# Five of eight masks of the softmax moved from TensorE to VectorE, and four normalisations from VectorE to ScalarE

## The edit

The key tile and head group that a T tile belongs to is called its slot (8 per graph, four T tiles each). In slots 1, 3, 4, 5 and 7 the identity matmul is left out; after the exponential VectorE sets the barred entries of the slot's four tiles to zero in one 128x2048 instruction, and V waits for that one. The huge number becomes a power of two, so that adding it back gives exact zeros. Four of the six normalisations of a graph (two of mid, two of late) are applied on ScalarE as scale and bias; VectorE computes the bias -mean*rstd in one 128x4 instruction. For the last graph they stay on VectorE. The orders of all engines are written anew: among others V.6 and V.7 of a graph move behind the first S tiles of the next one, and preparation of the next graph's mask is spread out. In the prologue, the loads of two graphs' adjacency and two memsets wait for other events, and the fillers that keep TensorE busy differ in number.

```diff
-NEVER = -1e30
+NEVER = -2.0 ** 100
+MASKED = (1, 3, 4, 5, 7)
+SCALAR_NORMS = {'mid': (2, 3), 'late': (0, 1)}
...
 # TensorE, T
-                    nc.tensor.matmul(bank_of(g, "T", n)[:, :], k_pack[:, h, kt * P:(kt + 1) * P], q_pack[:, h, :],
-                                     start=True, stop=False)
-                    nc.tensor.matmul(bank_of(g, "T", n)[:, :], ident16[:, :], barred[p][:, kt, :], start=False,
-                                     stop=True).then_inc(shifted, 1)
+                    if slot in MASKED:
+                        nc.tensor.matmul(bank_of(g, "T", n)[:, :], k_pack[:, h, kt * P:(kt + 1) * P], q_pack[:, h, :],
+                                         start=True, stop=True).then_inc(shifted, 1)
+                    else:
...
 # TensorE, V
-                    pe.wait_ge(exped, g * SCORE_TILES + GROUP * (n + 1))
+                    if n in MASKED:
+                        pe.wait_ge(masked, g * len(MASKED) + (MASKED.index(n) + 1))
+                    else:
+                        pe.wait_ge(exped, g * SCORE_TILES + GROUP * (n + 1))
...
 # ScalarE
+                if what == "apply" and g < GRAPHS - 1:
+                    src, dst = SOURCE[role], RESULT[role][n]
+                    act.wait_ge(offset_ready[role],
+                                len(SCALAR_NORMS[role]) * g + SCALAR_NORMS[role].index(n) + 1)
+                    for t in range(TILES):
+                        last = nc.scalar.activation(dst[:, t, :], src[:, t, :], ACT.Identity,
+                                                    bias=offset[role][:, t:t + 1], scale=rstd[role][:, t:t + 1])
+                    last.then_inc(normed[role], 1)
...
 # VectorE
+                if what == "mask":
+                    kt = n % TILES
+                    dve.wait_ge(exped, g * SCORE_TILES + GROUP * (n + 1))
+                    nc.vector.scalar_tensor_tensor(
+                        probs[n % 4][:, :, :], barred[p][:, kt:kt + 1, :].broadcast_to((P, GROUP, NODES)), -NEVER,
+                        probs[n % 4][:, :, :], ALU.add, ALU.min).then_inc(masked, 1)
...
+                if what == "offset" and g < GRAPHS - 1:
+                    dve.wait_ge(rstd_ready[role], g * per + (k + 1))
+                    nc.vector.scalar_tensor_tensor(offset[role][:, :].rearrange("p (t o) -> p t o", o=1),
+                                                   moments[role][:, :, 0:1], -1.0,
+                                                   rstd[role][:, :].rearrange("p (t o) -> p t o", o=1),
+                                                   ALU.mult, ALU.mult).then_inc(offset_ready[role], 1)
-                if what == "apply":
+                if what == "apply" or (what == "offset" and g == GRAPHS - 1):
...
 # GpSimd, prologue
+                    elif g == 1:
+                        pool.wait_ge(scored, 8)
                     elif g < 4:
-                        pool.wait_ge(scored, (8, 32, 40)[g - 1])
+                        pool.wait_ge(shifted, (20, 32)[g - 2])
...
+            pool.wait_ge(dve_consts, 2)
+            pool.wait_ge(gat_a_ready, 2)
```

More of the change, by code:

```diff
@@ L125 @@
[L125 to L129, removed]
@@ L200 @@
 ACT_ORDER = order("""
-    next.proj.0@0 mid.z.0@2 mid.ff1.0@2 mid.ff1.1@2 next.proj.1@0 mid.ff1.2@2 mid.ff1.3@2 late.high.0@3 attn.M.0@1
-    next.proj.2@0 late.degree.0@3 attn.T.0@1 attn.T.1@1 late.y3.0@3 late.near.0@3 attn.T.2@1 attn.T.3@1 attn.T.4@1
-    attn.T.5@1 late.elu.0@3 attn.T.6@1 late.part.0@3 late.h1.0@3 attn.T.7@1 attn.T.8@1 attn.T.9@1 mid.y1.0@2
-    attn.T.10@1 late.part.1@3 mid.h.0@2 mid.leaky.0@2 attn.T.11@1 mid.h.1@2 mid.leaky.1@2 mid.leaky.2@2 mid.leaky.3@2
-    mid.gat_top.0@2 late.near.1@3 attn.T.12@1 attn.T.13@1 mid.gat_exp.0@2 mid.gat_exp.1@2 mid.gat_exp.2@2
@@ L206 @@
-    mid.gat_exp.3@2 attn.M.1@1 attn.T.14@1 attn.T.15@1 late.elu.1@3 mid.gat_turn.0@2 mid.gat_turn.1@2 attn.C.0@1
-    mid.gat_turn.2@2 mid.gat_turn.3@2 attn.T.16@1 attn.T.17@1 attn.T.18@1 attn.T.19@1 attn.T.20@1 attn.T.21@1
-    attn.T.22@1 attn.T.23@1 attn.T.24@1 attn.T.25@1 attn.T.26@1 attn.T.27@1 attn.T.28@1 attn.T.29@1 attn.T.30@1
-    attn.T.31@1 mid.high.0@2 mid.C.1 late.agg.0 mid.back.0 late.agg.1 late.agg.2 late.agg.3
+    late.degree.0@3 attn.T.0@1 attn.T.1@1 late.y3.0@3 late.near.0@3 next.proj.2@0 attn.T.2@1 attn.T.3@1 attn.T.4@1
@@ new lines @@
+    late.elu.0@3 attn.T.5@1 attn.T.6@1 attn.T.7@1 late.part.0@3 late.h1.0@3 mid.apply.2@2 attn.T.8@1 attn.T.9@1
+    mid.y1.0@2 attn.T.10@1 attn.T.11@1 late.part.1@3 mid.h.0@2 mid.leaky.0@2 attn.T.12@1 mid.h.1@2 mid.leaky.1@2
+    mid.leaky.2@2 mid.leaky.3@2 mid.gat_top.0@2 late.near.1@3 mid.gat_exp.0@2 attn.T.13@1 mid.gat_exp.1@2 attn.M.1@1
+    mid.gat_exp.2@2 mid.gat_exp.3@2 attn.T.14@1 attn.T.15@1 mid.gat_turn.0@2 mid.gat_turn.1@2 attn.T.16@1 attn.T.17@1
+    late.elu.1@3 mid.gat_turn.2@2 mid.gat_turn.3@2 attn.T.18@1 attn.T.19@1 attn.T.20@1 attn.T.21@1 attn.T.22@1
@@ L210 @@
+    attn.T.23@1 attn.T.24@1 attn.C.0@1 attn.T.25@1 attn.T.26@1 attn.T.27@1 attn.T.28@1 attn.T.29@1 attn.T.30@1
+    attn.T.31@1 mid.apply.3@2 mid.high.0@2 mid.C.1 late.agg.0 late.apply.1@3 next.proj.0 mid.back.0 late.agg.1
+    late.agg.2 late.agg.3 next.proj.1 mid.z.0 mid.ff1.0 mid.ff1.1 mid.ff1.2 attn.M.0 mid.ff1.3 late.apply.0
+    late.high.0
 """)
 ACT_RAMP = order("""
-    next.proj.0@1 next.proj.1@1 attn.M.0@0 attn.T.0@0 attn.T.1@0 attn.T.2@0 next.proj.2@1 attn.T.3@0 attn.T.4@0
-    attn.T.5@0 attn.T.6@0 attn.T.7@0 attn.T.8@0 attn.T.9@0 attn.T.10@0 attn.T.11@0 attn.T.12@0 attn.T.13@0 attn.T.14@0
@@ new lines @@
+    attn.T.5@0 attn.T.6@0 attn.T.7@0 attn.T.8@0 attn.T.9@0 attn.T.10@0 attn.T.11@0 attn.T.12@0 attn.T.13@0 attn.M.1@0
+    attn.T.14@0 attn.T.15@0 attn.T.16@0 attn.T.17@0 attn.T.18@0 attn.T.19@0 attn.T.20@0 attn.T.21@0 attn.T.22@0
+    attn.C.0@0 attn.T.23@0 attn.T.24@0 attn.T.25@0 attn.T.26@0 attn.T.27@0 attn.T.28@0 attn.T.29@0 attn.T.30@0
+    attn.T.31@0 mid.C.1@0 mid.back.0@0 next.proj.0@2 next.proj.1@2 mid.z.0@0 mid.ff1.0@0 mid.ff1.1@0 mid.ff1.2@0
+    mid.ff1.3@0 attn.M.0@1 attn.T.0@1 attn.T.1@1 attn.T.2@1 attn.T.3@1 attn.T.4@1 attn.T.5@1 next.proj.2@2 attn.T.6@1
@@ L224 @@
+    attn.T.29@1 attn.T.30@1 attn.T.31@1 mid.apply.3@0 mid.high.0@0 mid.C.1@1 next.proj.0@3 late.agg.0@0 mid.back.0@1
+    next.proj.1@3 late.agg.1@0 late.agg.2@0 late.agg.3@0 mid.z.0@1 mid.ff1.0@1 mid.ff1.1@1 mid.ff1.2@1 mid.ff1.3@1
+    attn.M.0@2 late.apply.0@0 late.high.0@0
 """)
 ACT_DRAIN = order("""
-    next.proj.0@15 mid.z.0@13 next.proj.1@15 mid.ff1.0@13 mid.ff1.1@13 mid.ff1.2@13 mid.ff1.3@13 attn.M.0@14
-    late.degree.0@12 next.proj.2@15 late.high.0@12 attn.T.0@14 attn.T.1@14 late.y3.0@12 late.near.0@12 attn.T.2@14
@@ L228 @@
-    attn.T.3@14 attn.T.4@14 late.elu.0@12 attn.T.5@14 attn.T.6@14 late.part.0@12 late.h1.0@12 attn.T.7@14 attn.T.8@14
-    attn.T.9@14 mid.y1.0@13 late.part.1@12 attn.T.10@14 mid.h.0@13 mid.leaky.0@13 mid.leaky.1@13 mid.h.1@13
-    attn.T.11@14 mid.leaky.2@13 mid.leaky.3@13 mid.gat_top.0@13 late.near.1@12 attn.T.12@14 attn.T.13@14
-    mid.gat_exp.0@13 mid.gat_exp.1@13 mid.gat_exp.2@13 mid.gat_exp.3@13 attn.M.1@14 attn.T.14@14 attn.T.15@14
-    mid.gat_turn.0@13 late.elu.1@12 mid.gat_turn.1@13 attn.C.0@14 mid.gat_turn.2@13 mid.gat_turn.3@13 attn.T.16@14
@@ L233 @@
-    attn.T.17@14 attn.T.18@14 attn.T.19@14 attn.T.20@14 attn.T.21@14 attn.T.22@14 attn.T.23@14 attn.T.24@14
-    attn.T.25@14 attn.T.26@14 attn.T.27@14 attn.T.28@14 attn.T.29@14 attn.T.30@14 attn.T.31@14 mid.high.0@13
-    mid.C.1@14 late.agg.0@13 late.agg.1@13 mid.back.0@14 late.agg.2@13 late.agg.3@13 mid.z.0@14 mid.ff1.0@14
-    mid.ff1.1@14 mid.ff1.2@14 mid.ff1.3@14 attn.M.0@15 late.degree.0@13 late.high.0@13 attn.T.0@15 attn.T.1@15
-    late.y3.0@13 late.near.0@13 attn.T.2@15 attn.T.3@15 attn.T.4@15 attn.T.5@15 late.elu.0@13 attn.T.6@15
@@ L238 @@
-    late.part.0@13 attn.T.7@15 attn.T.8@15 late.part.1@13 attn.T.9@15 mid.y1.0@14 late.h1.0@13 attn.T.10@15
-    attn.T.11@15 mid.h.0@14 mid.leaky.0@14 mid.leaky.1@14 mid.h.1@14 mid.leaky.2@14 mid.gat_top.0@14 mid.gat_exp.0@14
-    late.near.1@13 attn.T.12@15 attn.T.13@15 mid.gat_exp.1@14 mid.leaky.3@14 attn.M.1@15 mid.gat_exp.2@14
-    mid.gat_exp.3@14 late.elu.1@13 attn.T.14@15 attn.T.15@15 mid.gat_turn.0@14 mid.gat_turn.1@14 attn.T.16@15
-    attn.T.17@15 attn.T.18@15 attn.T.19@15 attn.T.20@15 attn.T.21@15 mid.gat_turn.2@14 mid.gat_turn.3@14 attn.T.22@15
@@ L243 @@
-    attn.T.23@15 attn.C.0@15 attn.T.24@15 attn.T.25@15 attn.T.26@15 attn.T.27@15 attn.T.28@15 attn.T.29@15
-    attn.T.30@15 attn.T.31@15 mid.high.0@14 mid.C.1@15 late.agg.0@14 mid.back.0@15 late.agg.1@14 late.agg.2@14
-    late.agg.3@14 mid.z.0@15 mid.ff1.0@15 mid.ff1.1@15 mid.ff1.2@15 mid.ff1.3@15 late.high.0@14 late.degree.0@14
-    late.y3.0@14 late.near.0@14 late.elu.0@14 late.part.0@14 late.part.1@14 mid.y1.0@15 late.h1.0@14 mid.h.0@15
-    mid.leaky.0@15 mid.h.1@15 mid.leaky.1@15 mid.leaky.2@15 mid.leaky.3@15 mid.gat_top.0@15 late.near.1@14
```

(85 more changed lines are left out.)

266 lines of the change are left out of this document (110 added, 156 removed), and 11 rows, old and new, of the table FILL.

## The computation

```python
allowed = (adj > 0) | (swapaxes(adj, 1, 2) > 0) | eye
scores = einsum('bhqd,bhkd->bhqk', q * scale, k)
scores = where(allowed[:, None], scores, -inf)
attn = softmax(scores, axis=-1)
ctx = einsum('bhqk,bhkd->bhqd', attn, v)
...
x = layernorm(x + L0(x, adj))   # two more layernorms inside L0
x = layernorm(x + L1(x, adj))
x = layernorm(x + L2(x, adj))
x = layernorm(x + L3(x, adj))

def layernorm(x):               # the outer one
    return (x - mean(x)) / sqrt(var(x) + 1e-5)
```

## Where the time went without the edit

| what | value |
|---|---|
| median of 3 runs | 1235.72 us (1233.14 to 1238.31) |
| profiled execution: time, span | 1235.42 us, 1233.6 us |
| TensorE matmuls busy | 1191.6 us, 97% of the span |
| VectorE busy | 924.5 us, 75% |
| ScalarE busy | 700.3 us, 57% |
| GpSimd busy | 289.6 us, 23% |

### Profiler output for the unedited kernel

How to read it: one execution, slowest core, us unless ns; L and a number is a source line. 1 busy time by engine, 2 the same in 40 slices (tenths; PEclk the granted TensorE clock), 3 DMA queues, 4 the chain that set the end, 5 groups by cost and what they waited for, 6 DMA issues and landing times. The chain is left out here.

```text
span 1233.6 us, 20617 instructions
## 1 busy us (share of the span) xinstructions
PE 1191.6 (97%) x6928; PEld 740.1 (60%) x7011; DVE 924.5 (75%) x3019; ACT 700.3 (57%) x1413; POOL 289.6 (23%) x346
## 2 busy tenths in 40 slices
PE   6989999999999999999999999999999999999885
PEld 2545565666666576666656665665657656665553
DVE  5738486887969687886969789796978788795544
ACT  1335657473755748474665847375574747466432
POOL 2012040313223130313204031321303141221310
PEclk8979999999999999999999999999999999999998
DMA  7551233415051432306041241505133250300000
GB/s 170 133 127 43 69 78 84 89 41 114 18 139 34 103 70 69 87 24 149 18 121 52 70 103 36 120 19 133 39 102 71 70 128 4 84 1 2 9 9 9
DMA packets 30825, 87.59 MB, mean 71 GB/s; under 512 B 5120, under 2 KB 5632, under 8 KB 26624
## 3 DMA queue, kind: packets, MB, share of 16 engines
q1 hardware_dynamic: 25920, 68.97, 20.3%
q0 software_dynamic: 4608, 16.78, 8.1%
q10 hardware_dynamic: 192, 0.52, 0.2%
HBM read 77.60 MB, written 25.17 MB: 83 GB/s over the span
## 5 line engine op out<-in xcount | busy, mean ns | idle before, releaser
L1149 DVE CUSTOM_DVE_ANT_0 ring<-ring,barred 128x512 f32<-128x512 f32 x512 | 346.1, 705 | 34.6 <-PE ring L737 26.8
L981 ACT ACTIVATE probs<-ring 128x512 f32<-128x512 f32 x512 | 280.5, 597 | 126.9 <-PE ring L757 97.0
L755 PE MATMUL ring<-q_pack,k_pack 66*128 66x512 f32 x512 | 246.3, 522 | 4.0 <-DMA q_pack<-shift 3.9
L737 PE MATMUL ring<-k_pack,q_pack 65*128 65x512 f32 x512 | 244.8, 524 | 2.7 <-DMA k_pack<-bounce_k 2.6
L757 PE MATMUL ring<-barred,ident 128*128 128x512 bf16 x435 | 173.6, 399 | 0.0
L1362 POOL TENSOR_TENSOR spread_mid<-moments_mid,eps_tile 128x4 f32<-128x4 f32 x64 | 18.7, 292 | 615.6 <-DVE moments_mid L1167 615.6
L737 PEld LDWEIGHTS ring<-k_pack,q_pack 65*128 65x128 f32 x512 | 96.1, 193 | 57.7 <-issue 27.4
L772 PE MATMUL C_bank<-probs,values 128*32 128x512 f32 x1024 | 122.9, 599 | 0.0
L755 PEld LDWEIGHTS ring<-q_pack,k_pack 66*128 66x128 f32 x512 | 101.1, 197 | 29.4 <-ACT probs L981 11.1
L757 PEld LDWEIGHTS ring<-barred,ident 128*128 128x128 bf16 x512 | 50.5, 99 | 109.5 <-issue 96.7
L1052 ACT ACTIVATE agg_T<-B_bank 128x512 f32<-128x512 f32 x64 | 38.1, 596 | 127.8 <-PE B_bank L867 127.8
(11 more groups left out here) (155 smaller groups left out, 2116.5 us busy)
## 6 DMA issues: line engine op xcount, KB each, us to landing
q_pack<-bounce_q SPq DMA_DIRECT2D x62, 256.0 KB, 4.0
k_pack<-bounce_k SPq DMA_DIRECT2D x62, 256.0 KB, 5.2
codes<-adj POOLq DMA_DIRECT2D x16, 512.0 KB, 5.4
codesT<-adjT POOLq DMA_DIRECT2D x16, 512.0 KB, 5.2
bounce_k<-k_hi SPq DMA_DIRECT2D x16, 512.0 KB, 3.8
x_turned<-xT SPq DMA_DIRECT2D x16, 256.0 KB, 3.1
bounce_q<-q_hi SPq DMA_DIRECT2D x16, 256.0 KB, 2.3
bounce_q<-q_lo SPq DMA_DIRECT2D x16, 256.0 KB, 2.3
```

Source lines behind the costliest of these rows:

```text
L737: nc.tensor.matmul(bank_of(g, "S", n)[:, :], q_pack[0:ONE_ROW + 1, h, t * P:(t + 1) * P], k_pack[0:ONE_ROW + 1, h, :], start=True, stop=Tr ...
L755: nc.tensor.matmul(bank_of(g, "T", n)[:, :], k_pack[:, h, kt * P:(kt + 1) * P], q_pack[:, h, :], start=True, stop=False)
L981: nc.scalar.activation(probs[slot % 4][:, j, :], bank_of(g, "T", n)[:, :], ACT.Exp, scale=SCALE).then_inc(exped, 1)
L1149: nc.vector.tensor_tensor_reduce(out=bank, in0=bank, in1=barred[p][:, n % TILES, :], scale=1.0, scalar=-3e38, op0=ALU.add, op1=ALU.max, ac ...
```

## A guess before measuring

TensorE's own work was taken to bound the steady part. Removing identity matmuls saves 4.3 us per graph, 69 us in sixteen; about two thirds, roughly 45 us, was counted, giving 1190 us, range 1168 to 1222 us.

## Measured

Run time went down by 2.8%.

The changed kernel took 1201.93 us (median of 4 runs, 1200.55 to 1203.6), the kernel before 1237.01 us beside it: a ratio of 0.9718, with a 95% interval from 0.9694 to 0.9741, or about 35 us less.

What follows compares the result with a forecast made beforehand.

Steps and rivals of the forecast that it cites:

- a graph costs TensorE's own work: Steady part: TensorE is busy without a gap, so its work sets each graph's roughly 70 us while other engines stay below.
- the lost third: Steady part: VectorE at 96% can't meet every bank and mask in time, so about two thirds of TensorE's saving counts.
- The worth of the identity matmuls: T tiles on TensorE: an estimated 0.215 us for each of 20, 4.3 us per graph and 69 us in sixteen.
- VectorE's load: VectorE per graph: masks added, norms removed and offsets added net +6.5 us, giving 62.9 us against TensorE's 65.7 us.
- a mask 2.1 us: VectorE's 128x2048 mask instruction: about 2.1 us, extrapolated from smaller instructions, 10.4 us for five.
- The move of the norms: Four normalisations leave VectorE: about 4.5 us off it per graph, while four small offsets bring back 0.6 us.
- way to a slower kernel: VectorE's queue sets the pace: three quarters of its idle stays, 73.1 us per graph, about 1285 us; chance of slower 0.07.
- forecast as 4 to 5: ScalarE per graph: gains 4 to 5 us on 43 and stays off the path.
- Start and end: Start and end of the kernel: chains through single engines, which should hardly change.
- forecast of 45 us: Whole kernel: roughly 45 us saved, about two thirds of TensorE's 69 us; chance of faster 0.87.

## Looking back

### Why the prediction held, and which of its reasons did not

The main cause of the measured outcome is the removal of 20 identity matmuls per graph from TensorE, which bounds the steady part: with these matmuls put back and nothing else undone, the kernel took 1239.63 us, against 1201.93 us with the change and 1237.01 us before. They are worth 38 us, 2.7 us per graph; everything else in the change nets to a loss of 0.2 to 0.5% (with identity matmuls everywhere and no masks on VectorE, the kernel took 1239.65 us, ratio 1.0035).

*What bounds the kernel.* The prediction said that a graph costs TensorE's own work. That was right for the kernel with its identity matmuls: with them everywhere and the rest of the change in place, the chain of waits runs over TensorE for the whole of a graph of 71.3 us. With them gone it holds no longer in full, as the lost third shows. What bounds the kernel can't be read from the busy share, 97% before and after. The Trainium skill says so (Trainium Kernel Development and Optimization, Performance Expectations): matmul busy time is a bad metric because matmuls are pipelined. This trace agrees, since starts 0.49 us apart go with recorded durations that leave no gap, whether a second matmul lies between them or a wait for ScalarE.

*The worth of the identity matmuls.* The prediction counted 0.215 us for each, 4.3 us per graph, and took off a third. Its price was about right: 0.23 us on TensorE's chain, 4.6 us per graph. Only 2.7 us of that came, 59%. The norms on ScalarE and the new orders, together, lost 0.8 us per graph at the same matmuls (71.27 us with identity matmuls everywhere, 70.49 before); why is open. So a graph became 1.9 us shorter, where two thirds of 4.3 us, 2.9 us, had been forecast.

*The reason for the lost third.* This is the step that failed. The prediction blamed VectorE: at 96% in a fixed order it couldn't meet every bank of the ring and every mask in time. VectorE's load was forecast well (6.5 us more per graph, measured 6.9; a mask 2.1 us, measured 2.29). But with each mask cut to a sixteenth of its columns, and VectorE down from 63.6 to 54.1 us per graph, the kernel took 1202.34 us: no gain. In place of it the runs showed waits for ScalarE's exponentials, shared in part with VectorE. Where T tiles come in a run, ScalarE needs 0.5 us for an exponential; with the identity matmul TensorE needed about as long for a tile, without it 0.24 us, and then waits for a bank. The four tiles at a graph's end start 0.49 us apart with and without identity matmuls. Halving the exponentials of those slots gave 0.4 us per graph; with the masks cut short as well, and more of ScalarE's work in the graph attention, it was 0.66 us. With the exponentials halved, waits for them fell by 5.6 us in 470 us, and waits for the masks rose by 2.6 us: about half of the wait passes to the other engine. So about a third of the missing 1.9 us is shown by removal. The rest is only read from the traces: with all these cuts in place, one wait of 0.67 us for an exponential was left, and the four T tiles at a graph's end took 1.51 us instead of some 0.9.

*The move of the norms.* The prediction entered it as 4.5 us off VectorE per graph and nothing on the path. With the norms back on VectorE the kernel took 1232.09 us: nearly all of the gain hangs on this move too. With the masks also cut short it took 1213.79 us, so that 18 of those 30 us come back with less load on VectorE, whose masks and norms together had made it 67.0 us of a graph of 70.3. The prediction's way to a slower kernel was that VectorE's queue sets the pace. At 67 us VectorE's load did cost time, if not so much; at 63.6 us, the load after the change, cutting it gained nothing. The other 12 us are open. On ScalarE the four norms added 6.0 us per graph, forecast as 4 to 5: four instructions take 1.65 us there, some 1.1 us on VectorE.

*Start and end.* The prediction said they should hardly change. The start became 6.4 us shorter, measured at the first transfer of maxima. Before, TensorE's order had the second graph's projection after the third score tile; it waited 3.8 us for its input, VectorE stood idle 5.4 us, and the granted clock was 0.50 from 22.4 to 36.1 us. It had fallen before that wait began, after one of 2.6 us for the first packed keys. Moving the two projections behind later tiles, alone and in the kernel before, brought the mark forward by 3.6 us and the kernel to a ratio of 0.9973; the other 2.7 us of the start, which came with the other loads and fillers of the prologue, were not taken apart. The end became 4.3 us longer. Neither masks nor norms did that by themselves: from the maxima of the last graph to the end it took 151.7 us after the change, 151.5 with VectorE's masks cut short, 153.9 with identity matmuls everywhere and no masks on VectorE, 151.5 with the norms on VectorE, and 147.4 before. (Where only the projections were moved, whose end is that of the kernel before, it took 146.1, so the end varies by 1.3 us by itself.) What they share against the kernel before is the new order, and other numbers of fillers. Two pieces of that order lie on the changed kernel's chain at the end, the preparation of masks between a residual and its statistics:

```profile
1108.93 0.69 DVE no_edge L1152
1109.65 0.69 DVE codes L1288
1110.34 0.79 DVE stats_late L1203 x4
```

That would make 1.4 of the 4.3 us; they were not moved back, so it isn't shown, and the rest is open.

That the forecast of 45 us came near the measured 35 is in part luck. The worth of the matmuls came out as forecast, 2.7 us per graph against 2.9, but for another reason than the one given; the 0.8 us per graph that norms and orders cost together were left out; and of the start and the end, which were to change hardly, one gave 6.4 us and the other took 4.3.

### What to carry to other kernels

Work taken off the bounding engine counts in full only where the next engine in the pipe is faster than what is left: price it tile by tile against its consumer (here 0.24 us on TensorE against 0.5 us on ScalarE), not by its sum. VectorE at 93% of a graph cost nothing that cutting its masks could win back, and at 95%, with the norms back on it, most of the gain was gone: try a busy engine by cutting its work and by adding to it. In an in-order engine, put work that waits for a transfer behind all that can run without it, above all at the start; here that moved the first maxima forward by 3.6 us.

### What the runs showed of the hardware that was not expected

In the kernel before, TensorE had 2.6 us (until 21.9 us) and 3.8 us (23.5 to 27.2 us) without work shortly after its first score tiles were due. The granted clock was 1.00 from 19.0 to 22.4 us and 0.50, the lower level of 1.2 GHz, from there to 36.1 us: it fell after the first wait, stayed low through the second, and came back while the score tiles and fillers ran almost without a gap. The Trainium skill says that the throttled state is the default and activity releases it (TensorE: Matmul & The Clock Gate, Part 1); the trace agrees in that the clock came back during such work. After the change TensorE had neither wait, and the clock was 1.00 from 20.5 to 35.3 us. With the projections alone moved, it still fell, at 26.2 us, though TensorE's waits since 21 us were 0.84 us and less; so the long waits aren't all of the reason, and the rest is open. At the lower clock the score tiles started 0.88 us apart instead of some 0.65.

The mask, fp32 with a bf16 operand, takes 2.288 us for 2048 columns, where a 512-column instruction of the same kind, with other types, took 0.692 before: (2.288 - 0.692) / 1536, some 1.04 ns per column.

One norm, four 128x128 instructions, takes 1.65 us on ScalarE and 1.1 us on VectorE, though one exponential of as many columns, 512, takes ScalarE only 0.5 us.
